# A feed-forward block whose two square layers become seven half-size products

**Profiler page.** One profiled execution on the slowest core, in us unless ns is written; L12 is line 12 of the kernel. 1 busy time (PEld: TensorE's weight loads), 2 busy tenths in 40 slices (PEclk: granted clock), 3 DMA queues, 4 the chain that ended last, 5 costly groups with the idle time before them and its releaser, 6 DMA issues.

```text
span 5737.1 us, 47096 instructions; the slowest of 8 cores (5652.0 to 5737.1 us)
## 1 busy us (share of the span) xinstructions
PE 4747.7 (83%) x17920; PEld 1875.5 (33%) x17920; DVE 1191.2 (21%) x1330; ACT 1048.6 (18%) x1232; POOL 320.0 (6%) x590
## 2 busy tenths in 40 slices
PE   3966998898898875659999999995499999999953
PEld 1421333333333321224433334441144334344421
DVE  0024444445444533321100000001111000000011
ACT  1301344434444440111100000000011000000000
POOL 0000000000000001101000000001111000000011
PEclk9985677778777875558888889998888889899988
DMA  9340010010100018944333333444543334344444
GB/s 154 81 122 11 13 23 12 13 23 13 23 12 13 4 23 88 99 91 64 60 62 63 60 64 65 72 68 75 106 72 63 59 63 68 61 70 73 70 71 94
DMA packets 199241, 335.36 MB, mean 58 GB/s; under 512 B 96739, under 2 KB 107364, under 8 KB 195876
## 3 DMA queue, kind: packets, MB, share of 16 engines
q0 software_dynamic: 84256, 243.83, 29.0%
q1 hardware_dynamic: 114772, 88.53, 6.5%
HBM read 508.01 MB, written 46.40 MB: 97 GB/s over the span
## 4 chain that ended last, share of the span: by engine, by line
PE 75%; DVE 9%; DMA 8%; issue 4%; ACT 3%; another core or an unknown queue 1%; SPq 0%; DVEq 0%; POOL 0%; ACTq 0%; POOLq 0%
PE ps L418 34%; PE ps L399 9%; PE ps L314 7%; PE ps L295 5%; DVE Mparts L587 5%; PE ps L342 5%; DMA w3c<-w3T 5%; PE ps L375 4%; PE ps L268 3%; PE ps L435 3%; PE ps L279 2%; PE ps L346 1%; PE ps L318 1%; DMA Wa_sb<-W_attn 1%; ACT b_buf L518 1%
## 5 line engine op out<-in xcount | busy, mean ns | idle before, releaser
L418 PE MATMUL ps<-a_buf,hc 128*128 128x512 bf16 x4096 | 1024.6, 418 | 60.8 <-ACT b_buf L518 60.8
L418 PE MATMUL ps<-b_buf,hc 128*128 128x512 bf16 x4096 | 919.9, 386 | 63.1 <-ACT a_buf L518 57.6
L587 DVE TENSOR_REDUCE Mparts<-ps 128x1 f32<-128x1024 f32 (+1 forms) x640 | 715.7, 1118 | 782.1 <-PE ps L314 456.3
L476 ACT ACTIVATE PT<-ps 128x1024 bf16<-128x1024 f32 x640 | 654.3, 1024 | 925.0 <-PE ps L342 601.3
L314 PE MATMUL ps<-Kh,Qh 68*128 68x512 bf16 x1152 | 489.5, 507 | 228.3 <-DVE Mparts L587 187.0
L418 PEld LDWEIGHTS ps<-a_buf,hc 128*128 128x128 bf16 x4096 | 426.1, 105 | 658.9 <-issue 505.6
L418 PEld LDWEIGHTS ps<-b_buf,hc 128*128 128x128 bf16 x4096 | 401.9, 99 | 581.3 <-issue 175.3
L342 PE MATMUL ps<-Qh,Kh 68*128 68x512 bf16 x1280 | 561.0, 496 | 21.4 <-DMA Qh<-Mrow 21.4
L689 DVE SCALAR_TENSOR_TENSOR zbuf<-ps,w3s_bc 128x512 f32<-128x512 f32 x32 | 22.0, 688 | 2474.7 <-PE ps L435 2472.6
L295 PE MATMUL ps<-PT,Vh 128*65 128x512 bf16 x1280 | 511.4, 490 | 24.8 <-ACT PT L476 17.6
L435 PE MATMUL ps<-w3c,a_buf 128*128 128x512 bf16 x1024 | 275.3, 418 | 217.8 <-DMA w3c<-w3T 183.9
(11 more groups left out here) (83 smaller groups left out, 1908.7 us busy)
## 6 DMA issues: line engine op xcount, KB each, us to landing
hc<-h1q POOLq DMA_DIRECT2D x128, 512.0 KB, 5.2
hc<-h2q POOLq DMA_DIRECT2D x128, 512.0 KB, 5.2
w3c<-w3T POOLq DMA_DIRECT2D x128, 256.0 KB, 4.1
w1c<-w1q POOLq DMA_DIRECT2D x64, 256.0 KB, 4.5
w2c<-w2q POOLq DMA_DIRECT2D x64, 256.0 KB, 5.4
V_scr<-Vstag SPq DMA_DIRECT2D x32, 260.0 KB, 2.1
Vh<-V_scr SPq DMA_DIRECT2D x16, 520.0 KB
x_fm<-xT_b POOLq DMA_DIRECT2D x8, 1024.0 KB, 48.6
```

What stands on the lines that cost most here:

```text
L418: mm = e.matmul(bank(4 + ts), hc[hidx % 2][:, c, :], inbuf[:, cg, 512 * ts:512 * ts + 512], start=(cg == 0), stop=(cg == 31))
L476: e.activation(PT[pi % 2][:], psum[0:128, 512 * b0:512 * b0 + 1024], ACT.Exp).then_inc(pt_ok, 1)
L587: e.reduce_max(Mparts[:, j, chn:chn + 1], bank(0, n=512 * ntile), axis=AX.X).then_inc(p1_red, 1)
```

**Old kernel.**

| what | value |
| --- | --- |
| time, median of 3 runs | 5501.41 us (5489.73 to 5541.91) |
| span of the profiled execution, slowest core | 5737.1 us |
| spans of the eight cores in it | 5652.0 to 5737.1 us |
| busy in the profile: TensorE | 4747.7 us (83%) |
| busy: VectorE | 1191.2 us (21%) |
| busy: ScalarE | 1048.6 us (18%) |
| the chain that ended last | TensorE 75%, VectorE 9%, DMA 8%, issue 4%, ScalarE 3% |

**Task.**

```python
D_IN, D_HID = (1024, 4096)
def _tlin(x, w, s):
    return jnp.einsum('bsi,oi->bso', x, w) * s
h = jax.nn.silu(_tlin(x, w1_w, w1_s)) * _tlin(x, w2_w, w2_s)
h = jax.nn.gelu(_tlin(h, h1_w, h1_s), approximate=False)   # 4096 -> 4096
h = jax.nn.gelu(_tlin(h, h2_w, h2_s), approximate=False)   # 4096 -> 4096
ffn = _tlin(h, w3_w, w3_s)                                 # 4096 -> 1024
out = _layernorm(x + ffn)
```

**Patch.** The h layers are computed by the Winograd form of Strassen's scheme. The 4096x4096 weights are halved in both directions and the 1024 rows of a pass into two of 512. For each of 16 blocks (two output tiles, r and 16 + r, by 1024 rows) TensorE runs seven products of sixteen matmuls where the kernel before ran eight. Four products take sums of weight tiles, S1 to S4, that VectorE makes in place or in a slot of the ring; four take sums of activations, T1 to T4, that VectorE makes from the outputs of the layer before. Three banks serve a block, and two sets of three alternate; VectorE and ScalarE combine the partial results in float32 before the Gelus. T1 to T4 of h1's outputs do not fit beside those in use, so 15 of 16 chunks go through HBM, and so do 15 chunks of one quarter of h2's outputs. All weights share one ring of eight 4 KB slots. The gate uses all eight banks, four per output tile. The last product runs all 1024 rows of a pass by halves of w3's columns, so that w3 is read once per pass; its evictions are split between VectorE and ScalarE, the squares of the layer norm move to ScalarE, and the normalisation of the first pass is interleaved with the gate of the second.

```diff
+NRING = 8
+PASS = 368
+T2, T1, T3, T4 = range(4)
+B11, B21, B22 = range(3)
+S2, S1, A11, S4, S3, A12, A22 = range(7)
...
+        free = [(0, 0, i) for i in range(NRING)]
+        landed = [0] * NRING
+        self.of = {}
+
+        def place(name, end, sums=0, dmas=1):
+            free.sort()
+            pm_free, s_free, slot = free.pop(0)
+            landed[slot] += 16 * dmas
+            self.of[name] = (slot, pm_free, s_free, landed[slot])
+            free.append((end, sums, slot))
+
+        for p in range(2):
+            for idx in range(32):
+                place(("g", p, idx), pm_gate(p, idx, 3), dmas=2)
+            for hr in range(32 * p, 32 * p + 32):
+                place((hr, S3), pm_prod(hr, S3))
+                place((hr, A22), pm_prod(hr, A22))
+                place((hr, A11), pm_prod(hr, A11), sums=4 * hr + 3)
+                place((hr, A12), pm_prod(hr, A12))
+                place((hr, S1), pm_prod(hr, S1), dmas=0)
+                place((hr, S2), pm_prod(hr, S2), sums=4 * hr + 4, dmas=0)
+                place((hr, S4), pm_prod(hr, S4), dmas=0)
+            for nh in range(2):
+                for i in range(8):
+                    place(("w3", p, nh, i), pm_w3(p, nh, i))
...
+    Ra = at("Ra", 0, [128, 3, 16, 512], BF16)
+    Rb = at("Rb", 48 * KB, [128, 3, 16, 512], BF16)
+    x2fm_p = at("x2fm_p", 48 * KB, [128, 8, 1024], BF16)
+    zb = at("zb", 64 * KB, [128, 8, C], F32)
+    Tb = at("Tb", 96 * KB, [128, 4, 16, 512], BF16)
...
+    def sums(e, hr, which):
+        def slot(name):
+            return ring[wr.of[name][0]][:]
+
+        def landed(name):
+            e.wait_ge(w_in[wr.of[name][0]], wr.of[name][3])
+
+        for k in which:
+            _, pm_free, s_free, _ = wr.of[hr, k]
+            if k != S3 and pm_free:
+                e.wait_ge(pm, pm_free)
+            if k != S3 and s_free:
+                e.wait_ge(s_ok, s_free)
+            if k == S1:
+                landed((hr, S3))
+                landed((hr, A22))
+                e.tensor_tensor(slot((hr, S1)), slot((hr, S3)), slot((hr, A22)),
+                                ALU.add).then_inc(s_ok, 1)
...
+        def product(hr, k, b, first, xT):
+            if k in (S1, S2, S3, S4):
+                e.wait_ge(s_ok, 4 * hr + {S1: 1, S2: 2, S3: 3, S4: 4}[k])
+                w = ring[wr.of[hr, k][0]]
+            else:
+                w = ready((hr, k))
+            w = w.rearrange("p (c m) -> p c m", m=128)
+            for c in range(16):
...
+                mm = e.matmul(bank(b), w[:, c, :], xT[:, c, :], start=(first and c == 0),
+                              stop=(c == 15), skip_group_check=not first)
+            mm.then_inc(pm, 1)
...
-            for li, inbuf in enumerate((a_buf, b_buf)):
-                for o in range(32):
-                    k = 64 * p + 32 * li + o
-                    for half in range(2):
-                        hidx = 2 * k + half
-                        e.wait_ge(h_in[hidx % 2], 16 * (hidx // 2 + 1))
-                        for ts in range(2):
-                            if half == 0 and k > 0:
-                                e.wait_ge(h_ev, 2 * (k - 1) + ts + 1)
-                            for c in range(16):
-                                cg = 16 * half + c
-                                if o == 0 and ts == 0 and li == 0:
-                                    e.wait_ge(glu_ok, 2 * (32 * p + cg) + 2)
-                                if o == 0 and ts == 0 and li == 1:
-                                    e.wait_ge(h_ev, 2 * (64 * p + cg) + 2)
-                                mm = e.matmul(bank(4 + ts), hc[hidx % 2][:, c, :],
-                                              inbuf[:, cg, 512 * ts:512 * ts + 512],
-                                              start=(cg == 0), stop=(cg == 31))
-                        mm.then_inc(h_mm, 1)
+            for li, xin in enumerate((Ra, Rb)):
+                for r in range(16):
+                    hr = 32 * p + 16 * li + r
+                    a, b, cb = (3 * (r % 2) + i for i in range(3))
+                    if hr % 32 >= 2:
+                        e.wait_ge(cc, 5 * (hr - 2) + 5)
+                    else:
+                        e.wait_ge(glu_ok, 64 * p + 62 + 2 * (hr % 32))
+                    if li == 1 and r == 0:
...
+                    product(hr, S2, b, True, Tb[:, T2])
+                    if li == 1 and r == 0:
+                        e.wait_ge(t_ld[T1], 16 * (p + 1))
+                    product(hr, S1, cb, True, Tb[:, T1])
+                    if hr % 32 >= 2:
+                        e.wait_ge(gl_ok, 4 * (hr - 2) + 3)
+                    product(hr, A11, a, True, xin[:, B11])
+                    e.wait_ge(snap_ok, 2 * hr + 1)
+                    product(hr, S4, cb, False, xin[:, B22])
+                    e.wait_ge(cc, 5 * hr + 1)
+                    if li == 1 and r == 0:
+                        e.wait_ge(t_ld[T3], 16 * (p + 1))
+                    product(hr, S3, b, False, Tb[:, T3])
+                    e.wait_ge(snap_ok, 2 * hr + 2)
+                    product(hr, A12, a, False, xin[:, B21])
+                    e.wait_ge(cc, 5 * hr + 3)
+                    if li == 1 and r == 0:
+                        e.wait_ge(t_ld[T4], 16 * (p + 1))
+                    product(hr, A22, b, False, Tb[:, T4])
...
+            for nh in range(2):
+                for i in range(8):
+                    w = ready(("w3", p, nh, i)).rearrange("p (c m) -> p c m", m=512)
+                    for c4 in range(4):
+                        c = 4 * i + c4
...
+                            if nh == 1 and c == 0:
+                                e.wait_ge(zd if t % 2 == 0 else za, 8 * p + t // 2 + 1)
+                            if c < 16:
+                                x = Ra[:, B11, c] if t < 4 else Tb[:, T2, c]
+                            else:
+                                x = Ra[:, B21 if t < 4 else B22, c - 16]
+                            t4 = t % 4
+                            mm = e.matmul(bank(t), x[:, 128 * t4:128 * t4 + 128], w[:, c4, :],
+                                          start=(c == 0), stop=(c == 31))
+                    mm.then_inc(pm, 1)
...
+                    e.wait_ge(pm, pm_prod(hr, S1))
+                    e.copy(p5_t[:], bank(cb)).then_inc(snap_ok, 1)
+                    if hr > 0:
+                        e.wait_ge(gl_ok, 4 * hr)
+                    e.wait_ge(pm, pm_prod(hr, A11))
...
+                    e.activation(b12, u2_t[:], ACT.Gelu, scale=scale).then_inc(gl_ok, 1)
+                    e.wait_ge(cc, 5 * hr + 4)
+                    e.activation(xout[:, B22, r], u3_t[:], ACT.Gelu,
+                                 scale=scale2).then_inc(gl_ok, 1)
...
+        def t_first(q, x, r, dst):
+
+            e.tensor_tensor(p5_t[:], x[:, B22, r], b12_t[:], ALU.subtract).then_inc(tk, 1)
+            e.wait_ge(tk, 6 * q + 1)
+            e.tensor_copy(dst(T3), p5_t[:]).then_inc(tk, 1)
+
+        def t_next(q, x, r, dst):
+            e.tensor_tensor(dst(T1), b12_t[:], x[:, B11, r], ALU.subtract).then_inc(tk, 1)
+            e.wait_ge(tk, 6 * q + 3)
+            e.tensor_tensor(p5_t[:], p5_t[:], x[:, B11, r], ALU.add).then_inc(tk, 1)
+            e.wait_ge(tk, 6 * q + 4)
+            e.tensor_copy(dst(T2), p5_t[:]).then_inc(tk, 1)
+
+        def t_last(q, x, r, dst):
+            e.wait_ge(tk, 6 * q + 5)
+            e.tensor_tensor(dst(T4), x[:, B21, r], p5_t[:], ALU.subtract).then_inc(tk, 1)
...
+                    e.wait_ge(snap_ok, 2 * hr + 2)
+                    e.tensor_tensor(u2_t[:], bank(b), p1_t[:], ALU.add).then_inc(cc, 1)
+                    e.wait_ge(cc, 5 * hr + 1)
+                    e.wait_ge(pm, pm_prod(hr, S4))
+                    e.tensor_tensor(u2_t[:], bank(cb), u2_t[:], ALU.add).then_inc(cc, 1)
+                    if nxt:
+                        sums(e, hr + 1, (S1,))
+                    e.wait_ge(pm, pm_prod(hr, S3))
+                    e.tensor_tensor(u3_t[:], bank(b), p1_t[:], ALU.add).then_inc(cc, 1)
+                    e.wait_ge(cc, 5 * hr + 3)
+                    e.tensor_tensor(u3_t[:], u3_t[:], p5_t[:], ALU.add).then_inc(cc, 1)
+                    if nxt:
+                        sums(e, hr + 1, (S2, S3))
+                    if li == 0:
+                        e.wait_ge(gl_ok, 4 * hr + 2)
+                        e.wait_ge(cc, 5 * hr + 4)
+                        if 0 < r < 15:
+                            e.wait_ge(tst_st, 16 * (15 * p + r))
+                        t_first(q, xout, r, dst)
+                        e.wait_ge(gl_ok, 4 * hr + 3)
+                        t_next(q, xout, r, dst)
+                    e.wait_ge(pm, pm_prod(hr, A22))
+                    e.tensor_tensor(p1_t[:], bank(b), p1_t[:], ALU.add).then_inc(cc, 1)
+                    if nxt:
+                        sums(e, hr + 1, (S4,))
+                    if li == 0:
+                        e.wait_ge(gl_ok, 4 * hr + 4)
+                        t_last(q, xout, r, dst)
...
```

(241 more changed lines are left out.)

205 lines of the change are left out of this document (139 added, 66 removed).

**Estimate beforehand.** TensorE was taken to bound the rewritten stretch, starved only in w3. Savings of 553 us less 75 gave 478, scaled to 458: 5043 us; an earlier second pass, perhaps 20 more, made 5020 us, range 4890 to 5160.

**Effect.** Change in run time: -11.8%.

The kernel after takes 4862.18 us (median of 4 runs) against 5510.13 us for the kernel before: ratio 0.8817, 95% interval 0.8733 to 0.8901, so about 650 us faster. On another chip it was 0.8745 (0.8668 to 0.8822).

What follows compares the result with a forecast made beforehand.

Steps and rivals of the forecast that it cites:

- The clock charge: h layers: summed weights with fewer zeros and denser products lower TensorE's granted clock, charged at 60 us.
- the forecast's way to the other side: Both h layers fall to a clock near 0.65 on summed weights; about 5590 us; slower by over 1% given 0.03.
- The scaling by 5501 / 5737: Whole kernel: the 478 us saved in the profiled span, times 5501.4 / 5737.1, becomes 458 us.
- The w3 stage: Last product: one weight read per pass, eight slots and half the bytes remove about 195 of 217.8 us idle.
- the pass change: Between the passes: a second pass that starts earlier gives perhaps 20 us more.
- the eviction waits: h1 and h2: alternating sets of three banks remove 115 of the 124 us of waits.
- An eighth of the matmuls: h1 and h2: seven products for eight leave 7168 of 8192 matmuls, saving 128 us and 115 us.
- VectorE stays behind TensorE: h layers: VectorE needs at most 16.7 us a block beside 112 matmuls of 24 to 28 us.
- The 20 us for new starts: Starts of layers and passes: a charge of 20 us against the gain.

**Why the prediction was wrong: right way, too small a sum.**

The forecast was 5020 us, 4890 to 5160; the time was 4862 us, 28 us below the range. The kernel gained about 650 us where some 480 were forecast.

**The main cause.** The gain has two halves. TensorE stopped waiting, and it had an eighth less to do in the two square layers. Removing only the waits in the kernel before showed their sizes: alternating two pairs of PSUM banks in the h layers took 138 us off the span, and ten buffers for w3 instead of two took 222 us. Computing an eighth product in the kernel after gave back 204 us in the h layers. These make 564 of the 661.5 us between the two spans (5492.6 and 4831.1 us). With both wait repairs, and the second pass's input loaded early, but eight products, the span was 5122.5 us. Of the last 291 us, 208 lie in the h layers; the other 83 lie in the last product, the pass change, the gates and the end, and their parts were not tried one by one.

**The clock charge (60 us) was the step that failed outright.** The prediction read 0.86 in h1 and 1.00 in h2 and took the clock to follow the data, so that summed weights would lower it. The summed weights ran at 1.00 in both layers, also with eight products at 215.6 ns a matmul and no pause; the clock near 0.65 of the forecast's way to the other side showed nowhere in them. The Trainium skill, "TensorE: Matmul & The Clock Gate", section "Wait — 56ns, not 53.3ns?", gives 215.7 ns start to start for 512 columns at 2.4 GHz; by that, the trace agrees. The low clock was a trait of that execution: it took 5737.1 us where the timed runs took 5489.7 to 5541.9, and profiled again the same kernel ran both layers at 1.00. The first profile could have shown it beforehand. The window 3250 to 3500 us, read as h1, was h1 only up to 3366 us, at 0.91; the rest was h2, at 0.81. And in the stretch 2860 to 3220 us of h1, core 1 was granted 0.82 and core 3 1.00.

**The scaling by 5501 / 5737 was wrong for the same reason.** It took 20 us off the sum as if the excess lay everywhere. It lay in the gates and the h layers, with 92 and 152 us more busy time than in the second profile, of 5492.6 us. The waits and the pass change were as long there: w3's wait for weights was 186.8 us against 183.9.

**No single step makes the miss.** Without the clock charge and the scaling the forecast would have been 4940 us. The w3 stage, the pass change and the eviction waits were too small by 65, 26 and 19 us, and the saving in matmuls was too large by 39.

**An eighth of the matmuls: right mechanism, size too large.** It was priced at 128 + 115 = 243 us, partly at the lowered clock. At 216 ns the 1024 matmuls are 221 us, and the eighth product, put back, cost 204 us, as some waits shrank beside it.

**The eviction waits: right, undersized.** 115 us were forecast, and the two pairs of banks alone brought 134 in the h layers. The idle time in front of a matmul, which fell by 115.5 us, leaves out the overlap that a pause costs inside the busy time, here 18.7 us.

**The w3 stage: the largest mis-sized term.** Of 217.8 us of idle time 195 were forecast to go. From the first to the last matmul of the stage both passes took 490 us before and 230 after, 260 us. The waits hid a second cost, 45 us of busy time: between pauses the matmuls stood further apart, and at a lower granted clock (0.91 and 0.85 before, 0.99 after). The reason given, half the bytes, was not the cause of the wait for weights either: with ten buffers and w3 still read twice the wait was gone, and the stage took 264 us. The last 34 us came with the product in one piece, where the waits for evictions are 5.8 us instead of 32.2.

**The pass change: undersized, not read.** About 20 us were credited; 46 came. In the second profile of before, this is the timeline at the change of passes: the load of x2fm_p, the gate's input, stands on SyncE's queue behind four outputs, which wait for the layer norm.

```profile
4003.77 0.81 DVE L706 TENSOR_SCALAR outb<-zbuf,lnst 128x1024 f32<-128x1024 f32 x1 [0.18 <-DVE lnst L546]
4004.66 11.22 SPq L861 DMA_DIRECT2D out<-outb  x4
...
4015.97 0.38 SPq L851 DMA_DIRECT2D x2fm_p<-x2fm_scr  x1
...
4025.39 3.57 PE L399 MATMUL ps<-x2fm_p,w1c 128*128 128x512 bf16 x8 [46.83 <-DMA x2fm_p<-x2fm_scr]
```

And this is the timeline of the kernel after: the first gate matmul starts 0.95 us after the last product, with the evictions still under way, since the load is issued ahead of the outputs and the banks that the gate takes first are emptied first. Loading early alone, in the kernel before with its waits repaired, left waits of 20.1 us for the evictions and 13.4 us for the gate's at this place.

```profile
3675.56 2.48 DVE L899 SCALAR_TENSOR_TENSOR zb<-ps,w3s_bc 128x512 f32<-128x512 f32 x4 [49.28 <-PE ps L586]
...
3676.40 1.46 PE L526 MATMUL ps<-x2fm_p,ring 128*128 128x512 bf16 x6 [0.95 <-DVE zb L899]
```

**VectorE stays behind TensorE: right, though priced from the wrong row.** The estimate was 16.7 us a block, and 11.0 were measured in h1 (176.6 us in 383, at 24 us a block). A weight sum takes 1.22 us, not 2.28: the row used for the price, a 64x2048 multiply, has a float32 operand that its bf16 label does not show. The Trainium skill, "VectorE: DVE Perf Modes", section "The perf-mode tier table (the rule you actually need)", puts a bf16 tensor_tensor of 2048 elements in SBUF at 1224 ns and one in float32 at 2293 ns; the trace agrees, with 1216 to 1226 ns and 2276 ns.

**The 20 us for new starts held in size.** TensorE waits 22.2 us in the h layers, 19.0 of them for the sums of activations that come back from HBM at the start of h2, a cause that the prediction had not named.

**What to carry to other kernels.**

Before a clock enters a sum, compare the profiled execution with the timed ones and the same stretch on the other cores; work from an undisturbed stretch, and cut the windows where the stages meet. A wait of TensorE is worth more than the idle time in front of the instruction, here 134 us for 115.5 and 226 for 187, since pauses also thin out the busy time. When a rewrite has many parts, price the buffer depth and bank alternation by themselves: they brought 360 of 661 us here, and did so without the new algorithm.

**What the runs showed of the hardware that was not expected.**

Seven products of half size, with VectorE busy for a third to nearly half of the time beside them, ran as densely as plain matmuls: 378.7 of 379 us of h2 busy at a granted clock of 1.00.

The granted clock of cores that run the same instructions differed within one execution and within one die: over the same 360 us of h1 it was 0.82 on cores 0 and 1, 1.00 on 2 and 3, 0.85 on 4 and 5, and 0.83 on 6 and 7. Core 1 took 341.10 us for 1297 matmuls and core 3 336.99 us for 1545, or 263 and 218 ns each. The Trainium skill, "TensorE: Matmul & The Clock Gate", section "Seeing it yourself", describes a current limiter that holds a whole die at 13/16, 81.2%, of the clock; core 1's 0.82 is near that level, but core 3 of the same die was not held, and the measurement decides. Why one execution has it and another not was not tried.

With ten buffers the cast loads on GpSimd's queue kept up with TensorE in the last product: they brought 15.2 MB in 130 us, 117 GB/s, against 8.4 MB with two buffers. The DMA share was 0.84 with everything else that moved, 150 GB/s in all, and the view gives 1.07, all of the engines' time, from 3741 to 3761 us, so there was little left to draw on.
